# Edge stage of a graph network: spread and the take of u at other places, products z in two instructions

**Trace summary.** How to read it: one execution, slowest core, us unless ns; L and a number is a source line. 1 busy time by engine, 2 the same in 40 slices (tenths; PEclk the granted TensorE clock), 3 DMA queues, 4 the chain that set the end, 5 groups by cost and what they waited for, 6 DMA issues and landing times.

```text
span 7714.1 us, 119774 instructions
## 1 busy us (share of the span) xinstructions
PE 6783.2 (88%) x37036; PEld 3719.9 (48%) x37036; DVE 2894.8 (38%) x4694; ACT 1514.4 (20%) x2894; POOL 1869.0 (24%) x1651
## 2 busy tenths in 40 slices
PE   2587888888888888887799999999999999999999
PEld 1344444444444444443555555555555555555554
DVE  5566777767676767676400000111100000111000
ACT  2433333333333333333000000000000000000000
POOL 3155555555555555553000000000000000000000
PEclk8688888888888888888799999999999999999999
DMA  4233332333333332333477778778788888888776
GB/s 145 76 102 100 102 103 99 104 99 104 101 100 102 100 102 99 101 100 99 166 274 281 269 276 281 264 280 280 275 295 288 294 289 293 290 293 286 269 271 219
DMA packets 752006, 1479.81 MB, mean 192 GB/s; under 512 B 111459, under 2 KB 142883, under 8 KB 751395
## 3 DMA queue, kind: packets, MB, share of 16 engines
q1 hardware_dynamic: 698704, 1370.07, 50.8%
q0 software_dynamic: 52096, 108.11, 5.0%
q10 hardware_dynamic: 1106, 0.26, 0.0%
HBM read 1297.90 MB, written 180.36 MB: 192 GB/s over the span
## 4 chain that ended last, share of the span: by engine, by line
PE 51%; DVE 0%; SPq 0%; issue 0%; DMA 0%; DVEq 0%; ACT 0%
PE ps_a L1519 47%; PE ps_t L1563 1%; PE ps_t L1562 1%; PE ps_t L1565 1%; PE ps_t L1531 1%; PE ps_t L1567 0%; PE ps_t L1546 0%; PE ps_t L1547 0%; SPq L1249 0%; DVE sq L118 0%; DVE tmp L1387 0%; DVE h L111 0%; DVE sq L107 0%; DVE xc L106 0%; DVE small L108 0%
## 5 line engine op out<-in xcount | busy, mean ns | idle before, releaser
L1519 PE MATMUL ps_a<-ring,table 128*128 128x448 fp8e4 x19208 | 3655.8, 353 | 42.9 <-DVE table L119 42.9
L1519 PEld LDWEIGHTS ps_a<-ring,table 128*128 128x128 f16 x19208 | 1881.7, 98 | 1793.1 <-DVE table L119 44.4
L679 POOL DMA_INDIRECT gathered<-u_source,plan x1568 | 1770.5, 1129 | 1667.3 <-PE ps_u L880 1065.2
L807 DVE TENSOR_TENSOR x_sb<-ps_b,u 128x2048 f32<-128x2048 f32 x294 | 673.8, 2292 | 897.1 <-issue 461.2
L1317 POOL COPY hst<-h 128x896 f32 x28 | 26.4, 942 | 3926.5 <-PE ps_t L1531 2463.9
L707 ACT CAST unit<-ps_c 128x490 uint16<-128x490 f32 x1176 | 671.3, 571 | 1448.3 <-PE ps_c L865 1205.3
L865 PE MATMUL ps_c<-cell_hot,lane_hot 128*128 128x246 f16 x2548 | 625.8, 305 | 254.1 <-ACT unit L707 231.1
L902 PE MATMUL ps_m<-x_sb,M_sb 128*64 128x512 f32 x2352 | 801.1, 612 | 0.0
L798 DVE TENSOR_SCALAR cell_hot<-iota_n,cell,worth 128x246 f16<-128x246 f16 x2548 | 698.7, 347 | 0.0
L1343 ACT ACTIVATE agg<-ps_a 128x448 f32<-128x448 f32 x196 | 106.6, 544 | 2911.1 <-PE ps_a L1519 2911.1
L925 PE MATMUL ps_tw<-to_node,msg 128*65 128x128 f32 x3136 | 670.1, 385 | 2.3 <-ACT msg L721 1.3
(11 more groups left out here) (212 smaller groups left out, 3783.8 us busy)
## 6 DMA issues: line engine op xcount, KB each, us to landing
ring<-counts SPq DMA_DIRECT2D x392, 1792.0 KB, 6.9
ring<-counts SPq DMA_DIRECT2D x196, 1904.0 KB, 7.2
counts<-unit SPq DMA_DIRECT2D x196, 784.0 KB
dst_all<-targets_in_ring SPq DMA_DIRECT2D x197, 256.0 KB
gathered<-u_source,plan POOLq DMA_INDIRECT x1568
window<-u_target SPq DMA_DIRECT2D x394, 32.0 KB
shared<-in_basisT SPq DMA_DIRECT2D x4, 1584.0 KB, 9.2
u_source<-shared SPq DMA_DIRECT2D x7, 896.0 KB
```

The source lines that it names most:

```text
L679: pool.indirect_dma_start(gathered[q][:, i, :], None, Us, bass.IndirectOffsetOnAxis(ap=T["plan"][:, at:at + 1], axis=0)).then_inc(S[f"rows ...
L807: nc.vector.tensor_tensor(z[q][h], ps_b[:, :, :], u[h][:, :].unsqueeze(1).to_broadcast([P, 4, HG]), ALU.mult).then_inc(S["z_done"], 1)
L1519: last = mm(ps_a[:, b, 0:BC].rearrange("p (u c) -> p u c", u=BU), table[n % 2][:, k, :], cells, start=(k == 0), stop=(k == TILES - 1))
```

**Timings so far.**

- time, median of 3 runs: 7715.06 us (7701.82 to 7719.57)
- the profiled execution's own time: 7715.79 us
- its span: 7714.1 us
- TensorE busy (matmul): 6783.2 us, 88%
- VectorE busy: 2894.8 us, 38%
- ScalarE busy: 1514.4 us, 20%
- GpSimd busy: 1869.0 us, 24%

**Task.**

```python
p1 = jnp.tanh(p @ pp_W1 + pp_b1) @ pp_W2 + pp_b2
inter = jnp.concatenate([p1[idx_i], p1[idx_j]], axis=-1)
inter = inter @ pi_W1 + pi_b1
inter = inter @ pi_W2 + pi_b2
inter = inter @ pi_W3
inter = inter.reshape(inter.shape[0], D, N_BASIS)
i1 = jnp.einsum('ecb,eb->ec', inter, basis)
i1 = jnp.tanh(i1 @ ii_W1 + ii_b1) @ ii_W2 + ii_b2
out = jax.ops.segment_sum(i1, idx_j, num_segments=p1.shape[0])
```

**Change tried.** On TensorE the spread of a group's first half is issued one group earlier, between the fifth count and add_up. On ScalarE the take of the next group's second u stands behind the second take_turned. Each multiply is two instructions of two banks each; spread waits and signals by two banks as well, and all counts on the semaphores b_done and z_done are doubled to match.

```diff
                 # ScalarE, body(t, q)
                     empty(t, q, 2)
-                    if not last:
-                        take_u(nt, nq, 1)
                     if not first:
                         take_turned(g - 1, 1 - q, 0)
                     empty(t, q, 3)
                     if not first:
                         take_turned(g - 1, 1 - q, 1)
+                    if not last:
+                        take_u(nt, nq, 1)
                 # VectorE, multiply(t, q, h)
-                    dve.wait_ge(S["b_done"], s + 1)
                     dve.wait_ge(S["u_out"], s + 1)
                     if not (isinstance(t, int) and t == 0):
                         dve.wait_ge(S["m_done"], 2 * t + q - 1)
-                    nc.vector.tensor_tensor(z[q][h], ps_b[:, :, :], u[h][:, :].unsqueeze(1).to_broadcast([P, 4, HG]), ALU.mult).then_inc(S["z_done"], 1)
+                    for p in range(2):
+                        dve.wait_ge(S["b_done"], 2 * s + p + 1)
+                        pair = slice(2 * p, 2 * p + 2)
+                        nc.vector.tensor_tensor(z[q][h][:, pair, :], ps_b[:, pair, :], u[h][:, :].unsqueeze(1).to_broadcast([P, 2, HG]), ALU.mult).then_inc(S["z_done"], 1)
                 # TensorE, spread(t, q, h)
-                    if not (isinstance(t, int) and t == 0 and q == 0 and h == 0):
-                        pe.wait_ge(S["z_done"], s)
-                    pe.sem_inc(S["passed"], 1)
-                    for i in range(4):
-                        last = mm(ps_b[:, i, :], T["sel"][:, i, :], basis16[q][:, HG * h:HG * h + HG], start=True, stop=True)
-                    last.then_inc(S["b_done"], 1)
+                    for p in range(2):
+                        if not (isinstance(t, int) and t == 0 and q == 0 and h == 0):
+                            pe.wait_ge(S["z_done"], 2 * s + p - 1)
+                        pe.sem_inc(S["passed"], 1)
+                        for i in range(2 * p, 2 * p + 2):
+                            last = mm(ps_b[:, i, :], T["sel"][:, i, :], basis16[q][:, HG * h:HG * h + HG], start=True, stop=True)
+                        last.then_inc(S["b_done"], 1)
                 # TensorE, ahead of the loop, and body(t, q)
+                spread(0, 0, 0)
...
-                    spread(t, q, 0)
                     for k in range(4):
...
                     count(t, q, 4)
+                    if not last:
+                        spread(nt, nq, 0)
                     if not first:
                         add_up(g - 1, 1 - q, 0)
```

More of the change, by code:

```diff
@@ L650, in body @@
                         load_targets(*later)
-                        sp.wait_ge(S["b_done"], 2 * g + 2)
+                        sp.wait_ge(S["b_done"], 4 * g + 4)
                         sp.sem_inc(S["passed"], 1)
@@ L693, in take_u @@
                     if not (isinstance(t, int) and t == 0 and q == 0):
-                        act.wait_ge(S["z_done"], s - 1)
+                        act.wait_ge(S["z_done"], 2 * s - 2)
                     nc.scalar.copy(u[h][:, :], ps_u[:, :]).then_inc(S["u_out"], 1)
@@ L886, in spread @@
                     pe.wait_ge(S[f"bas{q}"], 16 * (t + 1))
-                    if not (isinstance(t, int) and t == 0 and q == 0 and h == 0):
-                        pe.wait_ge(S["z_done"], s)
-                    pe.sem_inc(S["passed"], 1)
-                    for i in range(4):
-                        last = mm(ps_b[:, i, :], T["sel"][:, i, :], basis16[q][:, HG * h:HG * h + HG], start=True, stop=True)
-                    last.then_inc(S["b_done"], 1)
+                    for p in range(2):
[5 more added lines that the diff above has]
+                        last.then_inc(S["b_done"], 1)
                 def product(g, q, k, early):
                     if k == 0:
-                        pe.wait_ge(S["z_done"], 2 * g + 2)
+                        pe.wait_ge(S["z_done"], 4 * g + 4)
                         if not early:
```

**Forecast.** In-order TensorE was taken to set the edge stage's pace. Per group 1.8 + 0.4 + 0.9 - 0.4 = 2.7 us, times 196 groups about 530 us, gave 7,185 us, moderated to 7,210 us; range 7,030 to 7,480 us.

**Effect.** Change in run time: +3.5%.

The changed kernel took 7981.78 us (median; 7959.03 to 7995.19), where the kernel before took 7711.9 us beside it: a ratio of 1.0348, 95% interval 1.0335 to 1.0362. It is slower by 3.5%, or 270 us.

A forecast was written before the change was run, and what follows sets the result against it.

The forecast's parts named there:

- The second turn no longer waits for z: about 1.8 us less.: Edge stage, TensorE's stop before the second turn: taking u after both copies was to save about 1.8 us a group.
- ScalarE's remote stop has no cause that the change touches.: ScalarE's own 1.27 us stop was to stay; TensorE's stop before the count was to shrink, counted as 0.4 us.
- Spread ahead of add_up only moves 1 us of TensorE work.: TensorE, edge stage: the earlier spread was to move 1 us of work and give DVE its banks before it asks.
- Shorter stops keep the clock up: 0.9 us.: TensorE's clock, edge stage: all at full clock would give back 2 to 2.5 us a group; 0.9 us was counted.
- Two more VectorE instructions add perhaps 0.2 us: DVE, edge stage: 11.7 us a group plus perhaps 0.2, a floor near 12; likely new waits for it, 0.4 us.
- The strongest way to slower: ScalarE's stop holds count and moved spread, clock falls, split products cost DVE 0.3 us a group: 7,775 us; slower 0.05.

**Why the prediction was wrong.**

The prediction was 7,210 us, a gain of 500 us; the kernel took 7,982 us, a loss of 270 us.

The main cause: spread, moved to the place between the fifth count and add_up, has there an additional stop and an additional signal of TensorE, because it works in two halves of two banks. That place lies right behind a stretch in which TensorE's signals of completion come late, and with the extra stop and signal the lateness goes on over it and into what follows. With the moved spread alone the kernel took 1.0% longer, with the split alone as long as before (ratio 1.001), with both 3.6%, and with the moved spread and only TensorE's side of the split 5.5%. With the moved spread and only VectorE's side it was 0.6%. Signals of TensorE were late for 3.4 us of a group before, for 6.4 us in the changed kernel and for 8 to 9 us with the moved spread and TensorE's side of the split; a group took 16.74, 18.10 and 18.92 us. Within the changed kernel, groups in which VectorE started late behind the moved spread took 19.2 us and the others 17.5 us. Whether the extra stop (a second wait, at which TensorE also raises a semaphore that nothing waits for) or the extra signal of completion does it was not separated: the runs had both or neither. Why signals come late at all stays open.

Point by point:

- "The second turn no longer waits for z: about 1.8 us less." This is the step that failed first. It took the wait for z, which ended last before, for the only one. The copy of the turned message also needs the first turn's signal, and that is itself late: 1.13 us in the median before, 1.84 us after. In the kernel before the copy started 1.80 us behind the turn's end, so that the take of u held it for the last 0.7 us alone. TensorE's stop before the turns was 1.84 us a group before and 1.78 us after. With the moved take of u alone the stop fell to 1.0 us, the stops before the counts grew to 1.56 us a group from 1.24, and the kernel gained 0.45%, about 0.17 us a group.
- "ScalarE's remote stop has no cause that the change touches." The remote stop, 1.27 us long before, was the clue that was passed over. It is ScalarE waiting for the signal of a count whose row ended over 2 us earlier. The change did touch it: 140 us of it in 2,000 us before, 292 us after, and TensorE's idle time before counts went from 1.24 to 2.40 us a group, which is 1.16 of the 1.35 us lost, against the 0.4 us of gain that the prediction counted.
- "Spread ahead of add_up only moves 1 us of TensorE work." It does more: alone it costs 1.0%, and with TensorE's stop and signal in its middle it has the whole loss. This is the step that turned the sign.
- "Shorter stops keep the clock up: 0.9 us." The stops did not get shorter, and the granted clock of the edge stage hardly moved: 0.856 before and 0.865 after.
- "Two more VectorE instructions add perhaps 0.2 us" to a floor near 12 us. Nearly right. Two halves take 2.36 us where one product took 2.29, 0.14 us a group, off the path: the split alone changed nothing that could be measured, and VectorE was busy for about 12 of 18.10 us.
- The strongest way to slower named the right place, the moved spread behind a held count, but priced it at 0.3 us a group and 7,775 us. It counted VectorE's instructions, and not TensorE's late signals; the group became 1.35 us longer.

The reasons were read from the ends of TensorE's rows, which are modelled. Between such an end and the start of who waits there were 2 us and more here which belong to neither row.

**What to carry to other kernels.**

Where an engine waits for TensorE, compare its start with the end of TensorE's row. In this kernel a gap of 1 to 3 us there, often named "remote", meant that the signal came late, and the reordering that only shortened the chain of rows gained 0.45%. An additional semaphore stop and signal on TensorE is not free everywhere: at one place of this loop it cost nothing (ratio 1.001) and at another 2.6% on top of the move. When a change has several parts that each look harmless, time the pairs too; here the single parts sum to 0.7% and together they cost 3.5%.

**What the runs showed of the hardware.**

- TensorE's signals come late in a stretch that starts at the second join of each group, and they come then in steps of about 0.73 us: behind the end of the join's row, changes were seen near 0.6, 1.35, 2.1, 2.8 and 3.55 us in group after group. The same 0.7 us shows in SyncE's issues of DMAs: in the changed kernel (1500 to 3400 us, up to 4.5 us behind a second join) 44 of them took 0.68 to 0.74 us and none 0.30 to 0.39 us, elsewhere 18 and 201. It is no mark of the stretch alone: in the kernel before 52 issues outside it took 0.7 us.
- In the same stretch ScalarE's signals reached TensorE in 0.04 us (median from the end of the copy to TensorE's instruction that waited for it). GpSimd issues gathers there, and SyncE the loads of basis and windows. What holds the signals back was not tried, and stays open. The Trainium skill (VectorE: DVE Perf Modes, "The TRN2 errata") warns that a high rate of increments on completion from one engine can deadlock another, and that such increments from several engines should be spaced where they are dense. It speaks of a deadlock and not of a delay, and no run here shows that the 2.6% have to do with it.
- The kernel before took 7579, 7605 and 7711 us in three calls on different chips. Its ratio to a changed kernel held all the same: 1.0348 on one and 1.0351 on another.
